# Scores in four quarters of the array, a moved ScalarE copy, and a held-back weight load in an attention and mixture-of-experts block

## The edit

There are three parts. The 64 remaining rows of the keys move into both row halves of the array: heads 0 to 5 lie in rows 0 to 63 and heads 6 to 11 in rows 64 to 127, so GpSimd scales 128 partitions by 744 elements instead of 64 by 1488, and the four products of the remainder (two sequences, two halves) each take a quarter of the array; ScalarE copies the 64 rows of `kT` and `qT` twice. There is no 65th row now: the bias `b_l` enters through the exponentials, as (minus_max - b_l) + b_l in two small instructions for each half, on GpSimd for the first half and on VectorE for the second. ScalarE copies `hn2T` ahead of the second half's exponentials instead of behind them. In the experts, the load of expert 1's weights also waits for the shared expert's twentieth product, and the splits of these weights move from ahead of expert 0 into it.

```diff
@@ -173,7 +174,7 @@
         qT = [sb(f"qT{p}", [MAIN, 2, TT], scope=att) for p in range(2)]
-        kT = [sb(f"kT{p}", [REM, TT], scope=att) for p in range(2)]
+        kT = [sb(f"kT{p}", [2 * REM, TT], scope=att) for p in range(2)]
         ks = [sb(f"ks{p}", [MAIN, 2, HEADS, TT], scope=att) for p in range(2)]
...
@@ -478,6 +485,8 @@
+            sp.wait_ge(sh_act, FC_SH * IDS_GROUP + 2)
+            apart(sp)
             next_in(1)
@@ -535,14 +544,27 @@
                 if isinstance(t, int) and t == 0:
-                    pool.wait_ge(mix_in_loaded, 16 * (KC + 1))
+                    pool.wait_ge(mix_in_loaded, 16 * MIX_LOADS)
                 pool.wait_ge(k_ready, upto(t, 0))
                 count_ge(pool, s_mm, 2 * upto(t, -2))
-                pool.tensor_tensor(ks[p][0:REM, 1], kT[p][:].unsqueeze(1).to_broadcast([REM, HEADS, TT]),
-                                   mix_in[0:REM, 1, :].unsqueeze(2).to_broadcast([REM, HEADS, TT]),
+                pool.tensor_tensor(ks[p][:, 1, 0:HALF], kT[p][:].unsqueeze(1).to_broadcast([MAIN, HALF, TT]),
+                                   mix_in[:, 1, 0:HALF].unsqueeze(2).to_broadcast([MAIN, HALF, TT]),
                                    ALU.mult).then_inc(ks1_ready, 1)
+            def first_bias(t, p):
+
+                if t == 0:
+                    pool.wait_ge(mix_in_loaded, 16 * MIX_LOADS)
+                pool.wait_ge(max_ready, 2 * upto(t, -1) + 1)
+                pool.tensor_tensor(below[0][:], minus_max[p][:, 0:HALF], bl_all[:, 0:HALF],
+                                   ALU.subtract).then_inc(below0_ready, 1)
+                pool.wait_ge(below0_ready, upto(t, 0))
+                pool.tensor_tensor(exp_bias[p][:, 0:HALF], below[0][:], bl_all[:, 0:HALF],
+                                   ALU.add).then_inc(bias0_ready, 1)
+
             def step(i, par):
+                if live(i, 0):
+                    first_bias(i, par)
                 if live(i, -2):
...
@@ -674,10 +702,10 @@
-                act.wait_ge(max_ready, 2 * upto(t, -1) + 1)
+                act.wait_ge(bias0_ready, upto(t, 0))
                 for h in range(HALF):
                     scores = ps_s[0][0:SP_, h * WIN:(h + 1) * WIN]
-                    nc.scalar.activation(scores, scores, ACT.Exp, bias=minus_max[p][:, h:h + 1],
+                    nc.scalar.activation(scores, scores, ACT.Exp, bias=exp_bias[p][:, h:h + 1],
                                          accum_out=ssum[p][:, h:h + 1])
@@ -697,21 +725,26 @@
                     exponentials_by_head(t, p)
-                if live(i, 0):
-                    exponentials_at_once(i).then_inc(exp_done, 1)
                 if live(i, -2):
...
                     nc.scalar.copy(hn2T[:, :, bass.ds(t * TT, TT)], ps_hn2T).then_inc(hn2T_ready, 1)
+                if live(i, 0):
+                    exponentials_at_once(i).then_inc(exp_done, 1)
                 if live(i, 1):
...
                     count_ge(act, ks1_ready, upto(t, -2))
-                    nc.scalar.copy(kT[p][:], ps_qk[REM:MAIN, 2, :]).then_inc(k_ready, 1)
+                    for half in range(2):
+                        ins = nc.scalar.copy(kT[p][half * REM:(half + 1) * REM], ps_qk[REM:MAIN, 2, :])
+                    ins.then_inc(k_ready, 1)
                     count_ge(act, s_mm, 2 * upto(t, -2))
                     nc.scalar.mul(qT[p][:, 0], ps_qk[:, 0, :], float(HD) ** -0.5)
-                    nc.scalar.mul(qT[p][0:REM, 1], ps_qk[0:REM, 2, :], float(HD) ** -0.5).then_inc(q_ready, 1)
+                    for half in range(2):
+                        ins = nc.scalar.mul(qT[p][half * REM:(half + 1) * REM, 1], ps_qk[0:REM, 2, :],
+                                            float(HD) ** -0.5)
+                    ins.then_inc(q_ready, 1)
                 if live(i, 1):
@@ -815,7 +848,11 @@
                     split_high(e + 1, 1 - p, 1)
+                if first:
+                    split_high(e + 1, 1 - p, 0)
                 expert_silu(e, 2)
+                if first:
+                    split_high(e + 1, 1 - p, 1)
                 expert_silu(e, 3)
@@ -829,8 +866,6 @@
             x_high(0, 0)
-            split_high(1, 1, 0)
-            split_high(1, 1, 1)
...
@@ -890,8 +922,11 @@
                 scores = ps_s[1][0:SP_, 0:HALF * WIN].rearrange("p (g m) -> p g m", m=WIN)
-                dve.wait_ge(max_ready, 2 * upto(t, 0))
-                dve.tensor_tensor(scores, scores, minus_max[p][:, HALF:HEADS].unsqueeze(2)
+                dve.wait_ge(below1_ready, upto(t, 0))
+                dve.tensor_tensor(exp_bias[p][:, HALF:HEADS], below[1][:], bl_all[:, HALF:HEADS],
+                                  ALU.add).then_inc(bias1_ready, 1)
+                dve.wait_ge(bias1_ready, upto(t, 0))
+                dve.tensor_tensor(scores, scores, exp_bias[p][:, HALF:HEADS].unsqueeze(2)
                                   .to_broadcast([SP_, HALF, WIN]), ALU.add).then_inc(shift_ready, 1)
@@ -928,6 +963,9 @@
                     greatest(par, 1)
+                    dve.wait_ge(max_ready, 2 * upto(i, 0))
+                    dve.tensor_tensor(below[1][:], minus_max[par][:, HALF:HEADS], bl_all[:, HALF:HEADS],
+                                      ALU.subtract).then_inc(below1_ready, 1)
                 if live(i, -2):
...
@@ -1234,7 +1270,7 @@
                 def weights(piece):
-                    if not last and not (first and piece < 2):
+                    if not last:
                         split_low(e + 1, 1 - p, piece)
@@ -1249,18 +1285,25 @@
                 weights(1)
+                if first:
+                    expert_act(e, 2)
+                    expert_act(e, 3)
+                    act_low(e, p, 2)
                 rows_out(2)
...
                 weights(3)
-                expert_act(e, 2)
-                expert_act(e, 3)
-                act_low(e, p, 2)
-                weights(4)
+                if not first:
+                    expert_act(e, 2)
+                    expert_act(e, 3)
+                    act_low(e, p, 2)
+                    weights(4)
                 if not last:
...
                 expert_act(e, 4)
+                if first:
+                    weights(4)
                 weights(5)
...
@@ -1293,17 +1336,31 @@
-            def mixed_scores(p, b):
-
-                g0 = HALF * b
+            def of_sequence(s):
+
+                rows = slice(0, SECOND) if s == 0 else slice(WIN, TT)
+                at = slice(0, SECOND) if s == 0 else slice(SECOND, SP_)
+                return rows, slice(s * WIN, (s + 1) * WIN), at
+
+            def main_scores(p, b):
+
                 for s in range(SEQS):
-                    rows = slice(0, SECOND) if s == 0 else slice(WIN, TT)
-                    keys = slice(s * WIN, (s + 1) * WIN)
-                    at = slice(0, SECOND) if s == 0 else slice(SECOND, SP_)
-                    ins = product(ps_s[b][at, 0:HALF * WIN].rearrange("p (g m) -> p g m", m=WIN), [
-                        (qT[p][:, 0, rows], ks[p][:, 0, g0:g0 + HALF, keys]),
-                        (qT[p][0:REM + 1, 1, rows], ks[p][0:REM + 1, 1, g0:g0 + HALF, keys])])
-                ins.then_inc(s_mm, 1)
+                    rows, keys, at = of_sequence(s)
+                    ins = nc.tensor.matmul(ps_s[b][at, 0:HALF * WIN].rearrange("p (g m) -> p g m", m=WIN),
+                                           qT[p][:, 0, rows], ks[p][:, 0, HALF * b:HALF * (b + 1), keys],
+                                           start=(b == 0), stop=(b == 1))
+                return ins
+
+            def other_scores(p):
+
+                for s in range(SEQS):
+                    rows, keys, at = of_sequence(s)
+                    for b in range(2):
+                        part = slice(b * REM, (b + 1) * REM)
+                        ins = nc.tensor.matmul(ps_s[b][at, 0:HALF * WIN].rearrange("p (g m) -> p g m", m=WIN),
+                                               qT[p][part, 1, rows], ks[p][part, 1, 0:HALF, keys],
+                                               start=(b == 1), stop=(b == 0))
+                return ins
@@ -1349,9 +1406,10 @@
                     pe.wait_ge(ks0_ready, upto(t, 0))
+                    count_ge(pe, prob_ready, upto(t, -1))
+                    main_scores(p, 0)
                     pe.wait_ge(ks1_ready, upto(t, 0))
-                    count_ge(pe, prob_ready, upto(t, -1))
-                    mixed_scores(p, 0)
+                    other_scores(p).then_inc(s_mm, 1)
                 if i == 0 or i == 1:
@@ -1362,7 +1420,7 @@
                 if live(i, 0):
-                    mixed_scores(par, 1)
+                    main_scores(par, 1).then_inc(s_mm, 1)
                 if i == TILES - 1:
...
                     pe.wait_ge(v1_ready, TILES)
```

More of the change, by code:

```diff
@@ L50 @@
 FFN_LOADS = 7
+MIX_LOADS = 4
 IN_PIECES, DOWN_PIECES = 4, 2
@@ L161, in audio_tower @@
         mix_in = sb("mix_in", [MAIN, 2, HEADS], scope=att)
-        bl_row = sb("bl_row", [REM + 1, HEADS], scope=att)
```

(27 more changed lines are left out.)

## The computation

```python
h = pool(x, w_tok)                                    # 64 x 62 x 192
q, k, v = layernorm(h) @ w_qkv + b_qkv                # 12 heads of 16; q scaled by 16 ** -0.5
attn = einsum('bhnd,bhmd->bhnm', q, k)
attn = einsum('bhnm,hg->bgnm', attn, w_l) + b_l       # mix of the heads, a bias per head
attn = softmax(attn, -1)
attn = einsum('bhnm,hg->bgnm', attn, w_w) + b_w
h = h + einsum('bhnm,bhmd->bnhd', attn, v) @ w_proj + b_proj
x = layernorm(h)
ids = top_k(sigmoid(x @ gate.T).T, 496)               # 496 tokens for each expert
out = scatter_add(silu(xg @ Wg) * (xg @ Wu) @ Wd * score, ids)
h = h + out + silu(x @ Ws_g.T) * (x @ Ws_u.T) @ Ws_d.T
```

## The kernel as it stood

| what | value |
|---|---|
| time, median of 3 runs | 859.2 us (859.0 to 860.65) |
| time of the profiled execution | 860.76 us |
| its span in the profile | 858.9 us |
| TensorE busy | 822.3 us (96%) |
| VectorE busy | 645.0 us (75%) |
| GpSimd busy | 473.1 us (55%) |
| ScalarE busy | 415.7 us (48%) |
| share of the chain that ended last: TensorE / VectorE / DMA | 85% / 6% / 3% |

### Profiler output for the unedited kernel

The page is one execution under the profiler, slowest core; times in us unless marked ns, Lnnn a source line. Parts: engine busy times, 40 slices in busy tenths (PEclk is TensorE's granted clock), DMA queues, the critical chain, the costliest instruction groups (busy, mean ns, idle before and its releaser), DMA issues.

```text
span 858.9 us, 16106 instructions
## 1 busy us (share of the span) xinstructions
PE 822.3 (96%) x4994; PEld 628.0 (73%) x4994; DVE 645.0 (75%) x1377; ACT 415.7 (48%) x1196; POOL 473.1 (55%) x389
## 2 busy tenths in 40 slices
PE   8899999999999999999999969999999999999993
PEld 6567666666677666655556658888888888888883
DVE  4888888888888888828766447778888888888852
ACT  2556666666666666531111235555555555555530
POOL 3666666666666666500000421767777766777754
PEclk9999999999999999999999979999999999999997
DMA  4621111111111110000101354666666666666422
GB/s 102 158 52 47 46 47 47 46 47 46 48 46 47 47 47 28 12 14 24 31 22 32 77 121 103 138 148 143 150 142 146 147 144 141 137 148 142 83 28 22
DMA packets 70720, 68.60 MB, mean 80 GB/s; under 512 B 34367, under 2 KB 58688, under 8 KB 70657
## 3 DMA queue, kind: packets, MB, share of 16 engines
q1 hardware_dynamic: 29490, 54.82, 23.3%
q0 software_dynamic: 40960, 12.99, 10.9%
q10 hardware_dynamic: 206, 0.01, 0.0%
HBM read 55.08 MB, written 12.44 MB: 79 GB/s over the span
## 4 chain that ended last, share of the span: by engine, by line
PE 85%; DVE 6%; DMA 3%; issue 2%; POOL 1%; SPq 1%; ACT 1%; POOLq 0%; DVEq 0%; ACTq 0%
PE bank L1287 53%; PE bank L1632 8%; PE bank L1425 7%; PE bank L1634 4%; PE bank L1317 3%; PE bank L1433 3%; DMA xp_in<-in_xp 2%; PE bank L1311 2%; DMA raw_in<-in_w_rem 2%; PE bank L1586 1%; PE bank L1362 1%; PE bank L1574 1%; PE bank L1441 1%; DVE picked L1002 0%; DVE base L1028 0%
## 5 line engine op out<-in xcount | busy, mean ns | idle before, releaser
L631 POOL DMA_INDIRECT out_h<-base,idx_s x64 | 141.9, 2217 | 83.0 <-DVE base L1217 47.9
L801 ACT ACTIVATE silu<-bank 128x496 f32<-128x496 f32 x96 | 56.1, 586 | 132.3 <-PE bank L1287 131.7
L1225 DVE TENSOR_TENSOR act_sh<-silu,bank 128x496 f32<-128x496 f32 x96 | 64.2, 670 | 62.8 <-PE bank L1287 52.4
L1632 PE MATMUL bank<-w_down,act_hi 128*124 128x384 f32 x360 | 102.9, 356 | 0.0
L1287 PE MATMUL bank<-ks,qT 128*64 128x372 f32 (+3 forms) x512 | 94.4, 488 | 2.0 <-issue 1.7
L541 POOL TENSOR_TENSOR ks<-kT,mix_in 64x1488 f32<-64x1488 f32 x32 | 85.4, 2668 | 14.1 <-ACT kT L711 13.3
L612 POOL DMA_INDIRECT xg<-rows_scratch,idx_g x56 | 74.3, 1326 | 30.0 <-issue 27.2
L1634 PE MATMUL bank<-w_down,act_lo 128*124 128x192 f32 x360 | 90.3, 251 | 0.0
L1287 PE MATMUL bank<-x_hi,w_hi 128*128 128x496 f32 x192 | 76.4, 398 | 6.3 <-DVE act_sh L1225 6.1
L1287 PE MATMUL bank<-x_hi,w_lo 128*128 128x496 f32 x192 | 75.3, 392 | 0.0
L1287 PE MATMUL bank<-x_rem,w_hi 128*128 128x496 f32 x192 | 74.9, 390 | 0.0
(11 more groups left out here) (178 smaller groups left out, 1876.2 us busy)
## 6 DMA issues: line engine op xcount, KB each, us to landing
raw_in<-in_w_main SPq DMA_DIRECT2D x16, 768.0 KB, 5.8
raw_in<-in_w_rem SPq DMA_DIRECT2D x32, 384.0 KB, 7.4
raw_down<-in_wd SPq DMA_DIRECT2D x16, 576.0 KB, 4.8
xT_in<-in_xT SPq DMA_DIRECT2D x32, 186.0 KB, 2.4
xp_in<-in_xp SPq DMA_DIRECT2D x32, 186.0 KB
rows_scratch<-row SPq DMA_DIRECT2D x32, 100.8 KB
out_h<-base SPq DMA_DIRECT2D x8, 372.0 KB
out_h<-base,idx_s POOLq DMA_INDIRECT x64, 7.0
```

The source lines that it names most:

```text
L631: pool.indirect_dma_start(out=out_rows, out_offset=bass.IndirectOffsetOnAxis(ap=idx_s[p][:, j:j + 1].bitcast(U32), axis=0), in_=yo[p][:, j ...
L1225: dve.tensor_tensor(act_full[f % 2], silu[f % 2][:], ps_u[f % 2][:, 0:CAP], ALU.mult).then_inc(act_ready, 1)
L1632: nc.tensor.matmul(ps_y[j % 2][0:SLOTS, 0:2 * C], act_hi[p][:, f, slots], w_down[p][:, f].rearrange("p a c -> p (a c)"), start=(f == 0), s ...
```

## Forecast, written ahead of the run

TensorE looked like attention's limit, with a VectorE and ScalarE ring nearly as tight. From 859 us, 24 for the longer ring less 7 in the experts gave 876 us; the prediction was 875 us, between 846 and 889.

## Timing with the edit

New time over old: 1.0038, so close to no change.

| | before | after |
|---|---|---|
| time, median of 6 runs each | 860.22 us | 864.05 us |
| ratio after to before, 95% interval | | 1.0038 (1.002 to 1.0055) |
| time of the profiled execution | 860.76 us | 863.99 us |
| its span | 858.9 us | 861.9 us |

What follows compares the result with a forecast made beforehand.

Steps and rivals of the forecast that it cites:

- Who sets the end of a tile: Attention: TensorE looks like the limit, but a ring through VectorE and ScalarE is nearly as tight, period 10.81 us.
- The slack: Attention: ScalarE waits 0.48 us for VectorE ahead of the second half's exponentials, the ring's only slack.
- the ring: Attention: VectorE from row sums to next maximum, 7.34 us, then through the exponentials to row sums, 3.47 us.
- The growth of the ring: Attention, each tile: 0.9 for GpSimd's instructions + 0.37 for the copy - 0.48 slack = 0.8 us longer.
- The price of a small GpSimd add or subtract: Between maximum and first exponential: estimated 0.4 us each, 0.9 us for two with handovers.
- The copy: Attention: ScalarE's copy of hn2T moves into the ring and adds 0.37 us a tile.
- From tiles to time: Attention: 0.8 us a tile over about 30 tiles makes 24 us more.
- The handover: First expert: moving the splits removes most of TensorE's 6.1 us wait and some slow clock; about 7 us saved, net.
- The sum: Whole kernel: 859 + 24 for attention - 7 for the experts = 876 us.
- The other side: Attention: ring hides the small instructions, TensorE alone sets the period; 831 us with the 7 us; chance of faster 0.27.
- the 0.65 us taken for TensorE: Attention scores: four quarters at once save about a quarter of two 1.48 us stretches, some 0.65 us a tile.

## Afterwards

### Why the prediction was right in direction and wrong in size

**Main cause.** The change made the kernel slower by 3.8 us because each tile of attention takes 11.21 us instead of 10.82. TensorE's granted clock was 1.00 all through attention in both. Three parts add up to these 0.39 us. The small instructions for b_l (a subtraction and an addition on GpSimd for the first half, the same on VectorE for the second) cost 0.35 us: without them the period was 10.86 us. Copying hn2T ahead of the second half's exponentials costs 0.24 us: with the copy put back as well it was 10.62 us. The scores in quarters bring 0.20 us. With the quarters and the handover to the experts alone, the kernel took 847.35 us, 1.7% (1.3 to 2.1%) less than before. The parts were measured one after the other, the instructions for b_l first; in another order they could share the 0.39 us differently.

**Who sets the end of a tile: right.** The prediction said that a loop from tile to tile, a ring, was nearly as tight as TensorE: VectorE works from the row sums of one tile to the first maximum of the next, then the exponentials, half of them behind VectorE's additions, lead to the next row sums. Instructions put between the maximum and the first exponential would lengthen it. With the two GpSimd instructions for b_l made twice the kernel took 879.64 us, 2.1% (1.6 to 2.6%) more than before, so they are not hidden. The slack that it read, 0.48 us of ScalarE waiting, matches what TensorE held the ring up by: with only the quarters and the handover the period was 10.35 us in the tiles where VectorE and GpSimd did not collide, and 10.81 - 0.48 = 10.33 us.

**The growth of the ring: the term that failed.** The forecast was 0.8 us a tile; measured were 0.39. The price of a small GpSimd add or subtract had been put at 0.4 us, from a power that takes 0.55 us. It takes 0.20 us: the first exponential was delayed by 0.57 us instead of 0.9. The copy was put at its full 0.37 us, but the exponentials behind it start 0.27 us after it does, 0.30 us after the first half's are done. With these sizes the forecast's sum is 0.57 + 0.30 - 0.48 = 0.39 us. That it fits to the hundredth is partly luck, for the sum left two things out. The quarters bring the second half's maximum 0.61 us forward, and VectorE's own two instructions for b_l stand in the second half's way, the first of them for 0.68 us instead of 0.17 because GpSimd's subtraction for dT, the difference of the two frames of each pair, runs beside it. With that subtraction moved away the period was 11.06 us. No run had the instructions for b_l and the moved copy without the quarters, so what the slack alone would have paid for is not shown.

**From tiles to time.** 28 periods at 0.39 us would be 10.9 us, but attention ends only 9.2 us later, since the first tiles come closer together than before (10.15 instead of 12.48 us between the first two). By the traces most of that is the 65th row of the keys, the bias row that the change does without: before, VectorE copied the bias into it for the first two tiles, 2.10 us for the second one, and its scaling of the keys started 3.92 us after the row sums there; after the change there is no such copy, and it started 1.69 us after them. With the handover put back as it was, the changed kernel took 869.22 us, 1.06% (0.86 to 1.26%) more than before, which is 9.1 us of 859.4: attention's loss, measured by itself.

**The handover: 7 us forecast, 5.6 measured in the changed kernel.** TensorE's wait of 6.1 us in the first expert is gone, and with it the slow clock, 0.50 from 506 to 514 us. ScalarE's longest wait for weights that are still landing fell from 5.8 to 2.4 us. Part comes back in the second expert, where a wait of 2.0 us is new.

**The sum.** Forecast were 24 - 7 = 17 us more. In the traces the last expert starts 9.2 - 5.6 = 3.6 us later, and the times are 3.8 us apart. Nearly all of the miss is the ring's 0.4 us a tile, and of that the GpSimd price is 0.33 us and the copy 0.07.

**The other side** was that the ring hides the small instructions and TensorE alone sets the period, 831 us. Without the instructions for b_l the kernel took 855.47 us, 0.6% (0.4 to 0.8%) less than before instead of 0.4% more, and the period fell from 11.21 to 10.86 us, which refutes the first half. And even without them and with the copy back the period was 10.62 us, a gain of 0.20 us instead of the 0.65 us taken for TensorE. That 0.65 was itself too much: by their records a tile's scores became 0.43 us shorter (2.96 to 2.53 us), and a quarter of 2.96 would have been 0.74.

**What stays open.** Added to the kernel before, the handover alone measured 0.17% less (from 0.42% less to 0.08% more), below the 0.65% that its 5.6 us would be, while its stretch of the trace is shorter by 5.7 us. In that one execution the tiles ahead of it came 2.7 us later, with a granted clock of 0.50 to 0.66 for some 4 us in the first tiles and with inputs that landed late in three others; whether this is so in most executions was not found. So the handover's worth is shown in the changed kernel, and not in the kernel before.

### What to carry to other kernels

Before taking work off an engine that looks full, follow the ring that goes from one tile to the next through the other engines. Its parts always add up to the period (here 7.34 + 3.47 = 10.81 us), so the sum proves nothing; the waits inside it tell how much slack it has. Here that was 0.48 us, and a change that gave TensorE back some time but put 0.57 us and a copy into the ring lost. An instruction of six elements is not free where another engine waits for it, but a row of another operation is a poor price for it: the power of one element took 0.55 us, the add of six 0.20. Moving work forward can also move it into a collision, as the quarters did with VectorE's normalised row. A copy can stand where ScalarE idles before and be in the way after, so re-read the order of an in-order engine when the waits around it move.

### What the runs showed of the hardware

Here a small VectorE instruction was held for as long as a GpSimd instruction beside it. VectorE's subtraction of two tiles in SBUF, 126x6, took 0.68 us in each tile where GpSimd's 0.70 us subtraction had started 0.05 us before it, and 0.17 us once that was moved away. The normalised row (124x192) took 0.66 us instead of 0.38 us beside the same GpSimd instruction. Where both have to fit into a ring this counted: with the collision gone the period was 11.06 instead of 11.21 us, though the gain was not seen in the kernel's time. With the quarters and the handover alone, one tile in which the row missed that instruction took 10.35 us, and its neighbours took 10.62.

The Trainium skill, page "SBUF — State Buffer", section "Who interferes with whom", says that a VectorE instruction with two inputs in SBUF contends with a GpSimd instruction that reads SBUF, that `tensor_scalar` can enter a mode that contends too if its operands meet certain conditions, and that the later one "fully blocks". The trace agrees on who waits for whom: both VectorE instructions started after GpSimd's and ended 0.03 and 0.12 us after its end. That is less than the 0.17 and 0.37 us that they take alone, so part of their work was done by then.
